# Entering VectorE's loop in the middle of a batch, one row sum later, and one accumulator in another bank

## What was changed

It does three things. VectorE's work on a batch is cut in two functions behind the last `split_h`, and its loop now runs from the counts of C1 of one batch to the end of stage A of the next; the first part of batch 1 becomes straight code. In the batches after the first, `sum_d` number 3 stands no longer between the last `split_h` and the first count, but behind the seventh count. And tile 1 of W2 has bank 3 in place of bank 6, which tiles 0 and 2 have.

```diff
-    fixed = {("W1x", 0): 5, ("W1", 0): 6, ("W1x", 1): 0, ("W1", 1): 1, ("C2", 3): 2, ("W1x", 3): 0, ("W1", 3): 1}
+    fixed = {("W1x", 0): 5, ("W1", 0): 6, ("W1x", 1): 0, ("W1", 1): 1, ("C2", 3): 2, ("W1x", 3): 0, ("W1", 3): 1, ("W2", 1): 3}
...
-            def graph(b, more, first=False):
+            def first_layer(b, first=False):
                 for i in range(NT):
                     dve.wait_ge(acc_full, full(b, "Z", i))
...
                 split_h(b, NT - 1)
-                done = 1 if first else len(Z_SUMS)
-                sum_d(b, done)
+                if first:
+                    sum_d(b, 1)
+
+            def other_layers(b, more, first=False):
+                done = 1 if first else len(Z_SUMS) - 1
                 if first:
                     done += 1
                     sum_d(b, done)
...
                     invert_count(b, e)
                     if e >= 1:
                         make_g_lo(b, "C1", e - 1)
-                    if first and e == FIRST:
+                    if e == (FIRST if first else FIRST + 1):
                         done += 1
                         sum_d(b, done)
...
-            graph(0, True, first=True)
+            first_layer(0, first=True)
+            other_layers(0, True, first=True)
+            first_layer(1)
             with nc.Fori(1, B - 1, engines=(mybir.EngineType.DVE,), head_slot={mybir.EngineType.DVE: 0}) as b:
-                graph(b, True)
-            graph(B - 1, False)
+                other_layers(b, True)
+                first_layer(b + 1)
+            other_layers(B - 1, False)
```

## The computation

```python
h = jnp.maximum(_layernorm(x), 0.0)
deg = jnp.sum(adj, axis=-1, keepdims=True)
agg = jnp.einsum('bij,bjf->bif', adj, h) / jnp.maximum(deg, EPS)
x = x + jax.nn.relu(jnp.einsum('bnf,of->bno', jnp.concatenate([h, agg], axis=2), W))      # layer 0

h = jnp.maximum(_layernorm(x), 0.0)
# hypergraph_conv(v, W, b), H = (adj != 0), w = first row of adj:
#   Dn = 1 / (H @ w),  Be = 1 / H.sum(axis=0)   (0 where not positive)
#   Dn * (H @ (Be * (H^T @ (v @ W^T)))) + b
t = jax.nn.relu(hypergraph_conv(h, adj, W1, b1))                                         # 256 -> 512
x = x + hypergraph_conv(layer_norm(t, gamma, beta), adj, W2, b2)                         # 512 -> 256
```

## Baseline

| | |
|---|---|
| median of 3 runs | 1019.27 us (1019.26 to 1021.53) |
| the profiled execution | 1022.07 us, span 1020.1 us |
| TensorE matmuls busy | 1006.4 us (99%) |
| VectorE busy | 798.3 us (78%) |
| ScalarE, GpSimd busy | 414.3 us (41%), 459.7 us (45%) |
| the chain that ended last | TensorE 90%, VectorE 6%, issue 2%, ScalarE 1% |

### Its profile

One profiled execution on the slowest core, in us unless ns is written; L12 is line 12 of the kernel. 1 busy time (PEld: TensorE's weight loads), 2 busy tenths in 40 slices (PEclk: granted clock), 3 DMA queues, 4 the chain that ended last, 5 costly groups with the idle time before them and its releaser, 6 DMA issues.

```text
span 1020.1 us, 20050 instructions
## 1 busy us (share of the span) xinstructions
PE 1006.4 (99%) x6416; PEld 909.1 (89%) x6416; DVE 798.3 (78%) x1673; ACT 414.3 (41%) x995; POOL 459.7 (45%) x956
## 2 busy tenths in 40 slices
PE   7999989999999999999999999999999999999998
PEld 3898988989989899898998989898898989989898
DVE  5989678786887869879688786877878778788783
ACT  2246422364324643256422554235632366233351
POOL 4686623634245451545506455063541735327150
PEclk9999999999999999999999999999999999999999
DMA  9540142500434014430146201461024700331001
GB/s 351 205 144 22 41 147 86 204 22 28 159 119 169 21 41 144 174 114 21 41 144 218 79 12 41 146 237 70 0 65 141 262 26 0 97 131 43 1 1 42
DMA packets 44884, 102.15 MB, mean 100 GB/s; under 512 B 5552, under 2 KB 22192, under 8 KB 44848
## 3 DMA queue, kind: packets, MB, share of 16 engines
q1 hardware_dynamic: 44848, 101.70, 28.7%
HBM read 93.26 MB, written 8.42 MB: 100 GB/s over the span
## 4 chain that ended last, share of the span: by engine, by line
PE 90%; DVE 6%; issue 2%; ACT 1%; DMA 0%; DVEq 0%; ACTq 0%; SPq 0%
PE acc L607 22%; PE acc L466 16%; PE acc L467 16%; PE acc L571 5%; PE acc L534 5%; PE acc L532 5%; PE acc L519 5%; PE acc L552 4%; PE acc L575 3%; PE acc L514 2%; PE acc L547 2%; PE tp L561 2%; PE acc L504 2%; DVE d_scrap L1000 1%; DVE tiles_sb L1061 1%
## 5 line engine op out<-in xcount | busy, mean ns | idle before, releaser
L466 PE MATMUL acc<-tiles_sb,H 128*128 128x256 f32 (+1 forms) x1024 | 242.8, 281 | 0.0
L467 PE MATMUL acc<-tiles_sb,H 128*128 128x256 f32 x1024 | 241.2, 279 | 0.0
L607 PE MATMUL acc<-plain_sb,adjT_in 128*128 128x257 f32 x1024 | 223.2, 380 | 0.0
L607 PEld LDWEIGHTS acc<-plain_sb,adjT_in 128*128 128x128 f32 x1024 | 194.5, 190 | 27.9 <-issue 0.5
L466 PEld LDWEIGHTS acc<-tiles_sb,H 128*128 128x128 f32 x1024 | 192.8, 188 | 0.2
L467 PEld LDWEIGHTS acc<-tiles_sb,H 128*128 128x128 f32 x1024 | 192.5, 188 | 0.2
L849 POOL TENSOR_TENSOR neg_mean<-zero,x_mv 128x1 f32<-128x1 f32 x64 | 19.2, 300 | 251.1 <-DVE x_mv L1149 251.1
L466 PE MATMUL acc<-g_sb,HT 128*128 128x256 f32 x512 | 118.5, 279 | 0.6 <-DVE g_sb L1031 0.2
L766 ACT ACTIVATE h_sb<-s_sb,nmr,rstd 128x256 f32<-128x256 f32 x64 | 38.5, 601 | 197.6 <-POOL nmr L873 197.6
L467 PE MATMUL acc<-g_sb,HT 128*128 128x256 f32 x512 | 117.7, 277 | 0.0
L534 PE MATMUL acc<-HT,g_sb 128*128 128x512 f32 x256 | 100.4, 392 | 0.0
(11 more groups left out here) (113 smaller groups left out, 1982.7 us busy)
## 6 DMA issues: line engine op xcount, KB each, us to landing
adj_in<-in_adj SPq DMA_DIRECT2D x64, 512.0 KB, 6.0
adjT_in<-in_adj_t SPq DMA_DIRECT2D x64, 512.0 KB, 3.5
x_sb<-in_x SPq DMA_DIRECT2D x32, 256.0 KB, 4.4
out<-s_sb SPq DMA_DIRECT2D x64, 128.0 KB, 4.0
cT_raw<-in_x_t SPq DMA_DIRECT2D x28, 256.0 KB, 3.9
wrow<-in_adj SPq DMA_DIRECT2D x8, 512.0 KB, 5.7
mean_row<-means SPq DMA_DIRECT2D x7, 512.0 KB, 3.5
w_raw<-in_w SPq DMA_DIRECT2D x3, 512.0 KB, 4.5
```

The costliest lines, as they stand in the source:

```text
L466: nc.tensor.matmul(acc(key, t)[:, 0:wide], lhs, hi, start=opens, stop=False)
L467: last = nc.tensor.matmul(acc(key, t)[:, 0:F], lhs, lo, start=False, stop=closes)
L607: last = nc.tensor.matmul(acc("A", i)[:, 0:F + 1], adjT_in[:, i % SLOTS, k, :], zb1[:, k, :], start=(k == 0), stop=(k == NT - 1))
```

## A guess before measuring

TensorE, busy 99% of the span, was taken to set the time. From 1019.3 us, 3.3 us for the loop's entry and 3.2 us for the bank were subtracted, giving 1012.8 us, between 1010.0 and 1016.0.

## On the chip

Faster: a run takes 0.52% less time than it did.

The changed kernel takes 1014.59 us (median of 6 runs, 1014.31 to 1015.68), the kernel before 1019.45 us (6 runs, 1018.58 to 1021.53). The ratio is 0.9948, with a 95% interval of 0.9936 to 0.996. It is faster, by 4.9 us by the medians, and 6.5 us were forecast.

What follows compares the result with a forecast made beforehand.

Steps and rivals of the forecast that it cites:

- The stall at the loop's entry: VectorE's entry from batch 0's straight code into its loop: moving it behind the last split of h gains 3.3 us.
- The step that failed: At the moved loop entry, before the first count: an entry of 5.6 us delays the counts by about 3.8 us.
- the place hides the stall: At the counts of C1: VectorE nearly catches up while TensorE computes three more C1 tiles; 1 us left for it.
- The stall's price: At Z of batch 1: TensorE loses 2.87 us idle, 0.83 and about 0.6 us in slow matmuls, or 4.3 us.
- the strongest rival: Late counts hold up C1's drains, TensorE idles and slows again; the sum costs 0.5 us a batch; about 1020 us.
- The bank: TensorE's load for W2 tile 2, each batch: no 0.42 us wait for tile 1's drain; eight times 0.4 is 3.2 us.
- The row sum: Moved into VectorE's 1.11 us wait before the eighth count: takes about 1.3 us, the 0.2 us excess has slack.

## Looking back

### Why the prediction was right in its direction and range, and one step was not

The gain has two causes of about the same size. The larger by the timed runs is a one-time stall of VectorE at the entry to its loop, which vanished; the other is an accumulator's bank, for which a weight load of TensorE no longer waits. The intervals overlap, so which is the larger is not shown. With the bank undone, so that only the moved loop entry and row sum remained, the kernel took 0.9973 of the time before (0.9963 to 0.9982), about 2.8 us less. With the bank alone it took 0.9983 (0.9971 to 0.9995), about 1.7 us less, or 2.6 us less where only executions at the same granted clock of 1.00 are compared. The whole change took 0.9948 (0.9936 to 0.996), 1014.59 us; 1012.8 us had been forecast, with 1010.0 to 1016.0 as the range.

**The stall at the loop's entry was found, and that it would stop to cost was right. How was wrong.** The step that failed was that the entry takes 5.6 us wherever it stands, so that only a place that hides it helps: the counts were to come 3.8 us late, with 1 us of it left on TensorE. In the changed kernel the branch into the loop took 0.6 us (186.9 to 187.5 us), against 5.7 us before, and the first count came when TensorE was done with its tile, not later. Neither the place nor lighter transfers did this. With 102 small instructions added to VectorE's code ahead of the loop, and the entry left where it was, under a DMA share of 0.99, the branch took 0.6 us too, and the kernel took 0.9973 of the time before, as much as the moved entry gave. With 154 added to the changed kernel, which makes 256 more than the kernel before has there, it took 4.8 us again, at that other place. So the number of instructions ahead of the loop decides in these kernels, and the new cut had changed that number, from 305 to 407 by the trace, as it made the first part of batch 1 straight code. The Trainium skill (Runtime: NRT & Kernel Launch, Instruction fetch mechanics) says that engines get their code in blocks of 256 instructions, ahead of need and in order, and that a taken branch to a block that is not there waits for a fetch. The runs agree: 256 more bring the stall back, 102 more do not. They do not show the size of the block, for a block of 128 would fit these three counts as well. In each of the three profiled executions with the stall, the view of the transfers has at least one instruction transfer of 0.01 MB between the branch and the loop's body, but it does not say for which engine. So the mechanism is the page's, and the dependence on the count is what was measured.

**That the place hides the stall was true as well, but was not what paid.** With the stall forced back at the counts, by the 154 added instructions, VectorE's first count came 4.48 us after the last split of h, against 1.43 us without the stall: 3.1 us late, where 3.8 us had been forecast. TensorE was busy in all of the 6 us around it, with no wait for a drain of C1, where 1 us of loss had been left. At the old place the same stall left TensorE idle for 2.7 to 2.9 us. So the strongest rival, that late counts stop TensorE as Z's late drains had, is ruled out, even for a kernel that has the stall.

**The stall's price was read from one execution.** 4.3 us were counted: 2.87 us idle, and the slower matmuls behind it. That execution took 1022.07 us, where the median was 1019.27 us, and behind the idle time the granted clock fell from 2.4 to 1.2 GHz for a while (0.64 in the mean of 150 to 154 us). In another execution with the same stall, of the kernel with the bank alone, TensorE was idle 2.68 us, the granted clock stayed at 1.00, and Z took 3.0 us longer than without the stall instead of 4.5 us. The mean granted clock lay below 1.00 in only 14 of 45 executions that had the stall at Z, so most seem to have paid the smaller price. Timed, the entry was worth 2.8 us (1.8 to 3.8). The forecast's 3.3 us came near by luck, for two errors worked against each other: 4.3 us was too much, and 1 us left over was too much.

**The bank was right in its mechanism and somewhat too large in its size.** 0.42 us a batch was the wait of a weight load. From the transposes ahead of it to C3 behind it TensorE gained 2.30 - 1.97 = 0.33 us. The rest goes at the next matmuls: they begin at 471.01 us, just as VectorE has made their tile at 470.95 us, and four of them take 0.74 us instead of 0.63 us, so the next wait seems to be there. Eight times 0.33 is 2.6 us, where 3.2 us had been forecast. The timed runs agree with 2.6 us: 1.7 us by the ratio, with 0.5 to 3.0 us as the interval, and 2.6 us between executions at the same clock.

**The row sum was judged rightly.** It was to fill VectorE's 1.11 us wait ahead of the eighth count, and it cost nothing: that count starts 1.89 us after the seventh, as before. With the sum alone put back between the last split and the first count, the kernel took 0.9938 of the time before (0.9921 to 0.9955), so the 0.9948 of the whole change lies within the interval.

### What to carry to other kernels

A gap behind a loop's entry, marked as issue and without any releaser, can belong to the code's layout: look at the time from the branch to the body's first instruction, and add small instructions ahead of the loop (102 did it here) before the loop is moved. If the gap then goes, it was the layout and not the place, and a later edit ahead of the loop may bring it back; an entry where the engine has time in hand is the more robust form, for here the stall cost TensorE nothing at such a place. A stall that occurs once should be weighed with the profiled execution's own time against the median, and a wait that is removed is worth only the distance to the next one.

### What was not expected of the hardware

The same matmuls at the same granted clock (1.00) ran at two paces within one execution. Two stretches of C4, in batches 2 and 3 of the changed kernel with 154 instructions added, in the timeline of TensorE; the last row of each fence is 20 matmuls after the first:

```profile
384.74 0.28 PE L467 MATMUL acc<-g_sb,HT 128*128 128x256 f32 x1
...
387.09 0.28 PE L467 MATMUL acc<-g_sb,HT 128*128 128x256 f32 x1
```

```profile
509.31 0.28 PE L468 MATMUL acc<-g_sb,HT 128*128 128x256 f32 x1
...
511.57 0.28 PE L468 MATMUL acc<-g_sb,HT 128*128 128x256 f32 x1
```

2.35 us and 2.26 us, so 118 and 113 ns from one to the next. Over C4 that is the half microsecond by which the batches of that execution differ, in the chain that ended last (the start of stage A in batches 2 to 4):

```profile
277.93 27.73 PE acc L608 x128
402.40 27.73 PE acc L608 x128
526.38 27.74 PE acc L608 x128
...
```

Up to the last batch the steps are 124.47, 123.98, 124.48, 124.48 and 123.98 us; in the changed kernel all are near 123.9 us. Three of these five, and the one ahead of them (from 153.48 us, so 124.45 us), are half a microsecond longer, which makes 2 us, the most of the 2.5 us by which this profiled execution (span 1015.5 us) was longer than that of the changed kernel (1013.0 us). The kernel with the 102 instructions and the bank shows it too: two of its six steps are 124.48 us, the others 123.9 to 124.0 us, and in the first of the two, 20 matmuls of C4 take 2.36 us (751.75 to 754.11 us). That is 1 us of the 1.2 us by which its profiled span (1014.2 us) is longer than that of the changed kernel. What sets the pace is open.
